# Attention steps of a windowed-attention and expert layer reordered, with the last stores and three expert loads moved

### Which function is being tuned?

```python
# per core: x is 2048 x 1024; 16 heads of 64, 4 key/value groups
q, k = rope(x @ Wq), rope(x @ Wk);  v = x @ Wv
mask = (|i - j| <= 256) | global[i] | global[j]        # 4 global positions
x = layernorm(x + softmax(q k^T / 8 + mask) v @ Wo)    # attention part
w, sel = top_k(x @ gate_w.T, 2);  w = softmax(w)
x = layernorm(x + sum_j w_j * (x @ expert_w[sel_j].T)) # 8 experts of 1024 x 1024
```

### What does the change do?

In each step all value units of a step now run one after the other; the score units of the next steps are spread over the step, with the projection half and the queries between them. Each step has one projection half, and tile 13 is finished inside the steps. The order of ScalarE, VectorE and GpSimd follows. ScalarE issues the last two x1 stores. Expert loads 5, 6 and 7 are issued behind the first four gathers (before, only load 7). The last slot, its store and the last output tile are worked in halves, the last output half stored by ScalarE. The diff, cut to its core:

```diff
+BIAS_AT = {4 + 2 * t: t for t in range(12)} | {27: 12, 28: 13, 30: 14, 31: 15}
+LATE_TILES = {"middle": {28: (12, 0), 29: (13, 0), 30: (13, 1)}, "variance": {29: 12, 30: 13},
+              "transposes": {30: 12, 31: 13}, "gate": {31: 12}}
...
@@ sync_program @@
         x_rows(1)
-        for t in range(NT):
+        for t in range(NT - 2):
             if t < 12:
                 b, turn = TURN["o", t, 1]
                 e.wait_ge(s_wr[b], turn + 1)
-                x_rows(t + 2)
+                x_rows(t + 2 if t < 10 else t + 4)
             if t == 9:
 
                 for b in range(2):
                     e.wait_ge(s_sf[b], bank_uses(24, b))
-                x_rows(14)
-                x_rows(15)
-            if t == 13:
-
-                for b in range(2):
-                    e.wait_ge(s_sf[b], bank_uses(NSTEP, b))
-                e.wait_ge(s_pv, NSTEP)
-                for ex in range(2, 5):
-                    converted_load(ex)
-                b, turn = TURN["o", 13, 1]
-                e.wait_ge(s_wr[b], turn + 1)
-                converted_load(5)
+                x_rows(12)
+                x_rows(13)
             e.wait_ge(s_x1, t + 1)
             e.dma_start(x1_d[128 * t:128 * (t + 1), :], AT[:, 1024 * t:1024 * (t + 1)]).then_inc(s_x1d, 16)
+
+        for b in range(2):
+            e.wait_ge(s_sf[b], bank_uses(NSTEP, b))
+        e.wait_ge(s_pv, NSTEP)
+        for ex in range(2, 5):
+            converted_load(ex)
+
         e.wait_ge(s_x1p, 4)
-        converted_load(6)
-
         e.wait_ge(s_ix, 1)
         for i in range(4):
             e.wait_ge(s_rg[i], 16)
-        converted_load(7)
-        for a in range(NS):
+        for ex in range(5, 8):
+            converted_load(ex)
+        for a in range(NS - 1):
             e.wait_ge(s_yr, a + 1)
             e.dma_start(y_d[128 * a:128 * (a + 1), :], YB[a % 2][:]).then_inc(s_yd[a % 2], 16)
 
-        for t in range(last_beside, NT):
+        for half in range(2):
+            e.wait_ge(s_yr, NS + half)
+            cols = slice(512 * half, 512 * (half + 1))
+            e.dma_start(y_d[128 * (NS - 1):128 * NS, cols], YB[(NS - 1) % 2][:, cols]
+                        ).then_inc(s_yd[(NS - 1) % 2], 16)
+
+        for t in range(last_beside, NT - 1):
             e.wait_ge(s_o, t + 1)
             e.dma_start(out_d[128 * t:128 * (t + 1), :], sums_of(t)).then_inc(s_out[t % 3], 16)
+        e.wait_ge(s_o2, 1)
+        e.dma_start(out_d[128 * (NT - 1):128 * NT, 0:512], sums_of(NT - 1)[:, 0:512]
+                    ).then_inc(s_out[(NT - 1) % 3], 16)
         for i in range(3):
-            e.wait_ge(s_out[i], 16 * len(range(i, NT, 3)))
+            e.wait_ge(s_out[i], 16 * len(range(i, NT, 3)) + (16 if i == (NT - 1) % 3 else 0))
 
...
@@ gpsimd_program @@
-                if u == 1 and i >= 4 and i % 2 == 0:
-                    add_bo((i - 4) // 2)
+                if u == 1 and i in BIAS_AT:
+                    add_bo(BIAS_AT[i])
...
-            if i == 25:
+            if i == 27:
                 b, turn = TURN["q", 3, 7]
                 e.wait_ge(s_wf[b], turn + 1)
                 expert_load(1)
-        for t in range(14, NT):
-            add_bo(t)
...
@@ tensor_program @@
-            if t % 2 == 0 and half == 0:
-                e.wait_ge(s_div, 4 * (t // 2 + 1))
+            e.wait_ge(s_div, 4 * (t // 2 + 1))
...
         for i in range(NSTEP):
-            c, p = i // 8, i % 8
-            mid, end = first_half_at(i)
+            if 0 < i < NSTEP - 1:
+                scores(i + 1, 1)
+            if i + 1 < NSTEP:
+                scores(i + 1, 2)
+            for u in range(UNITS[i]):
+                pv(i, u)
+            if i + 1 < NSTEP:
+                scores(i + 1, 3)
+            pv_globals(i)
+            if i + 1 < NSTEP and UNITS[i + 1] > 4:
+                scores(i + 1, 4)
+            if projection_at(i) is not None:
+                project(*projection_at(i))
+            if i + 2 < NSTEP:
+                scores(i + 2, 0)
+            for t in gates_at(i):
+                gate(t)
+            if transposes_at(i) is not None:
+                row_tile_transposes(transposes_at(i))
+            if global_keys_at(i) is not None:
+                global_keys(*global_keys_at(i))
             if queries_at(i) is not None:
                 queries(*queries_at(i))
-            if mid is not None:
-                project(mid, 0)
-            pv(i, 0)
-            if i + 1 < NSTEP:
-                scores(i + 1, 2)
-            pv(i, 1)
-            if global_keys_at(i) is not None:
-                global_keys(*global_keys_at(i))
-            pv(i, 2)
-            if i + 1 < NSTEP:
-                for u in range(3, UNITS[i + 1]):
-                    scores(i + 1, u)
-            for u in range(3, UNITS[i]):
-                pv(i, u)
-            pv_globals(i)
-            if i + 2 < NSTEP:
-                scores(i + 2, 0)
-                scores(i + 2, 1)
-            if transposes_at(i) is not None:
-                row_tile_transposes(transposes_at(i))
-            if second_half_at(i) is not None:
-                project(second_half_at(i), 1)
-            if gate_at(i) is not None:
-                gate(gate_at(i))
-            if end is not None:
-                project(end, 0)
+            if second_projection_at(i) is not None:
+                project(*second_projection_at(i))
 
...
         late_project(15, 0, 0, NC)
-        late_transposes(13)
+        late_gate(13)
         late_project(15, 1, 0, NC)
-        late_gate(13)
...
+            if a == NS - 1:
+                for half in range(2):
+                    for ci in range(NC):
+                        i = e.matmul(mp[a % 2][:, 512 * half:512 * (half + 1)],
+                                     XGT[a % 2][:, 128 * ci:128 * (ci + 1)],
+                                     EW[:, DynSlice(v + (1024 * ci + 512 * half), 512)],
+                                     start=(ci == 0), stop=(ci == NC - 1))
+                    i.then_inc(s_y, 1)
+                continue
...
@@ scalar_program @@
+        for u in range(2):
+            score_exp(1, u)
         for i in range(NSTEP):
             norm = transposes_at(i)
-            if i > 0:
-                denominators(i - 1)
             if norm is not None:
                 rstd(RL, RL_ST + 16 * (norm % 2), norm + 1)
+            if global_keys_at(i - 1) is not None:
+                global_key_exp(*global_keys_at(i - 1))
             if i + 1 < NSTEP:
-                for u in range(3):
+                for u in range(1 if i > 0 else 2, UNITS[i + 1]):
                     score_exp(i + 1, u)
-            if global_keys_at(i) is not None:
-                global_key_exp(*global_keys_at(i))
-            if i + 1 < NSTEP:
-                for u in range(3, UNITS[i + 1]):
-                    score_exp(i + 1, u)
-        denominators(NSTEP - 1)
-        rstd(RL, RL_ST + 16, 14)
+            denominators(i)
+            if i + 2 < NSTEP:
+                score_exp(i + 2, 0)
+
+        def x1_rows(t):
+            e.wait_ge(s_x1, t + 1)
+            e.dma_start(x1_d[128 * t:128 * (t + 1), :], AT[:, 1024 * t:1024 * (t + 1)]).then_inc(s_x1d, 16)
...
         rstd(RL, RL_ST, 15)
         late_normalise(14)
+        x1_rows(14)
         rstd(RL, RL_ST + 16, 16)
         late_columns(14)
+        x1_rows(15)
...
-            e.copy(YB[a % 2][:], mp[a % 2][:]).then_inc(s_yr, 1)
+            if a < NS - 1:
+                e.copy(YB[a % 2][:], mp[a % 2][:]).then_inc(s_yr, 1)
+                return
+            e.copy(YB[a % 2][:, 0:512], mp[a % 2][:, 0:512]).then_inc(s_yr, 1)
+            e.wait_ge(s_y, NS + 1)
+            e.copy(YB[a % 2][:, 512:1024], mp[a % 2][:, 512:1024]).then_inc(s_yr, 1)
...
+        e.wait_ge(s_o, NT)
+        e.dma_start(out_d[128 * (NT - 1):128 * NT, 512:1024], sums_of(NT - 1)[:, 512:1024]
+                    ).then_inc(s_out[(NT - 1) % 3], 16)
...
@@ vector_program @@
-            mid, _ = first_half_at(i)
-            _, end = first_half_at(i - 1)
             norm, var = transposes_at(i), variance_at(i)
+            for t in gates_at(i - 1):
+                gate_choice(t)
             if transposes_at(i - 1) is not None:
                 columns_copy(transposes_at(i - 1))
-            if gate_at(i - 1) is not None:
-                gate_choice(gate_at(i - 1))
             if i > 0:
                 divide(i - 1)
-            if second_half_at(i - 1) is not None:
-                projected(second_half_at(i - 1), 1)
-            if end is not None:
-                projected(end, 0)
+            if second_projection_at(i - 1) is not None:
+                projected(*second_projection_at(i - 1))
+            if global_keys_at(i - 1) is not None:
+                global_key_mask(*global_keys_at(i - 1))
+            if queries_at(i - 1) is not None:
+                query_rope(*queries_at(i - 1))
             if norm is not None:
                 x1_normalise(norm)
```

(130 more changed lines are left out.)

### What does the profiler show before the change?

The page is one execution under the profiler, slowest core; times in us unless marked ns, Lnnn a source line. Parts: engine busy times, 40 slices in busy tenths (PEclk is TensorE's granted clock), DMA queues, the critical chain, the costliest instruction groups (busy, mean ns, idle before and its releaser), DMA issues.

```text
span 530.9 us, 13526 instructions; the slowest of 8 cores (522.5 to 530.9 us)
## 1 busy us (share of the span) xinstructions
PE 451.9 (85%) x5485; PEld 242.4 (46%) x5485; DVE 336.5 (63%) x677; ACT 263.5 (50%) x382; POOL 260.4 (49%) x226
## 2 busy tenths in 40 slices
PE   0899989999989998999999896329999999999940
PEld 0656744444444444444544453314555555555510
DVE  8386867577677785976856567811121667666784
ACT  0124248867666675767778753002232344544553
POOL 8201014877757675667578581042225365455320
PEclk9999899999999999999999997559999999999985
DMA  8999933997969696925949219977446688898573
GB/s 129 177 190 189 184 106 42 120 128 133 120 126 131 139 114 133 191 71 66 165 146 196 71 60 312 295 285 278 143 137 200 182 286 268 265 286 266 203 256 131
DMA packets 27059, 91.83 MB, mean 173 GB/s; under 512 B 3376, under 2 KB 3764, under 8 KB 26104
## 3 DMA queue, kind: packets, MB, share of 16 engines
q0 software_dynamic: 12304, 44.87, 46.5%
q1 hardware_dynamic: 12968, 39.81, 22.7%
q10 hardware_dynamic: 1728, 6.29, 3.9%
HBM read 94.38 MB, written 35.39 MB: 244 GB/s over the span
## 4 chain that ended last, share of the span: by engine, by line
PE 70%; ACT 11%; DMA 10%; DVE 5%; issue 2%; POOL 1%; POOLq 0%
PE mp L1045 25%; PE wb L728 19%; ACT ES L1066 10%; PE sp L764 6%; PE pv L786 5%; DMA x1s<-AT 4%; PE mp_t L1028 3%; DMA XB<-xfm 3%; PE wb L735 2%; PE pv L791 2%; PE wb L691 2%; PE wt L833 1%; PE mp L958 1%; DMA XG<-x1s,RI 1%; PE wb L704 1%
## 5 line engine op out<-in xcount | busy, mean ns | idle before, releaser
L611 POOL TENSOR_TENSOR ES<-ES,CB 128x512 bf16<-128x512 bf16 (+1 forms) x88 | 125.6, 1437 | 130.3 <-ACT ES L1066 130.3
L1066 ACT ACTIVATE ES<-sp 128x1024 bf16<-128x1024 f32 (+1 forms) x152 | 144.8, 996 | 64.9 <-PE sp L764 63.6
L1045 PE MATMUL mp<-EW,XGT 128*128 x624 | 142.1, 381 | 0.1
L1172 ACT CAST YB<-mp 128x1024 bf16<-128x1024 f32 x39 | 39.5, 1013 | 116.2 <-PE mp L1045 115.8
L1045 PEld LDWEIGHTS mp<-EW,XGT 128*128 128x128 bf16 x624 | 59.8, 98 | 65.8 <-issue 1.9
L1671 DVE COPY XGT<-mp_t 128x1024 bf16<-128x1024 bf16 x39 | 27.0, 692 | 83.1 <-PE mp_t L1028 77.4
L637 POOL DMA_INDIRECT XG<-x1s,RI x39 | 37.1, 952 | 84.8 <-PE mp_t L1028 53.1
L764 PE MATMUL sp<-QP,KB 64*128 64x512 bf16 (+1 forms) x352 | 58.4, 349 | 9.8 <-ACT ES L1066 8.8
L786 PE MATMUL pv<-ES,VB 128*32 128x256 bf16 (+1 forms) x1408 | 57.2, 258 | 1.4 <-issue 1.3
L728 PE MATMUL wb<-WO,AT 128*64 128x512 bf16 x448 | 53.1, 379 | 1.4 <-DVE AT L1421 1.4
L728 PE MATMUL wb<-XB,WQ 128*64 128x512 bf16 x384 | 45.6, 380 | 1.2 <-issue 1.2
(11 more groups left out here) (201 smaller groups left out, 610.0 us busy)
## 6 DMA issues: line engine op xcount, KB each, us to landing
ewb<-ewt POOLq DMA_DIRECT2D x6, 2048.0 KB, 24.4
EW<-ewb SPq DMA_DIRECT2D x6, 2048.0 KB, 23.5
ys<-YB SPq DMA_DIRECT2D x39, 256.0 KB
XR<-xstd SPq DMA_DIRECT2D x16, 512.0 KB, 7.5
out<-ZA ACTq DMA_DIRECT2D x12, 512.0 KB
XB<-xfm POOLq DMA_DIRECT2D x8, 512.0 KB, 23.9
x1s<-AT SPq DMA_DIRECT2D x16, 256.0 KB, 7.4
EW<-ewt POOLq DMA_DIRECT2D x2, 2048.0 KB, 18.9
```

The lines of the kernel that those rows point to most:

```text
L611: e.tensor_tensor(v, v, bc(CB[:, mask:mask + 1], mdims), ALU.mult).then_inc(s_mask, 1)
L1045: i = e.matmul(mp[a % 2][:, 512 * half:512 * (half + 1)], XGT[a % 2][:, 128 * ci:128 * (ci + 1)], EW[:, DynSlice(v + (1024 * ci + 512 * ha ...
L1066: e.activation(dst, src, AF.Exp, scale=0.125).then_inc(s_sr[n % 2], 1)
L1172: e.copy(YB[a % 2][:], mp[a % 2][:]).then_inc(s_yr, 1)
```

### How fast was the old version?

| what | value |
|---|---|
| time, median of 3 | 531.73 us (lowest 531.03) |
| profiled execution | 532.68 us, span 530.9 us |
| busy, share of the span | TensorE 85%, VectorE 63%, ScalarE 50%, GpSimd 49% |
| TensorE busy from 100 to 325 us (in the steps) | 210.6 of 225 us, granted clock 1.00 |
| granted clock by fortieths, 27th to 30th | 0.9, 0.7, 0.5, 0.5 |
| chain that ended last | TensorE 70%, ScalarE 11%, DMA 10%, VectorE 5% |

### What did the forecast say?

The prediction took TensorE as the limit in the attention steps, its longest wait being for ScalarE's exp. It summed 531.7 - 8 - 3 - 2 + 6 - 2 to about 523 us, said 524 for small new waits, range 514 to 533.

### Faster or slower?

Change in run time: +3.1%.

| | before | after |
|---|---|---|
| time, median | 534.4 us | 550.4 us |
| ratio, 95% interval | | 1.031 (1.020 to 1.042) |
| spans of the eight cores | 522.5 to 530.9 us | 531.5 to 549.1 us |
| TensorE busy, slowest core | 451.9 us | 453.1 us |

A forecast was written before the change was run, and what follows sets the result against it.

The forecast's parts named there:

- Result stores behind the loads, +6: In the slots: three loads, about 24 us, delay the third result copy up to 12 us; half booked, 6 us lost.
- Steps, -8: In the attention steps: spreading score units among other matmuls removes TensorE's whole wait for ScalarE's exp, 8 us gained.
- Last x1 store, -3: Behind the steps: issued from ScalarE's queue, the last x1 store lands before the slot index, 3 us gained.
- Gathers beside no load, -2: First gather, 6.9 us beside expert 6's load: with that load held back, 2 us gained.
- End in halves, -2: At the kernel's end: last result stored and finished in halves, about 2 us off the tail.

### Why was the prediction wrong?

The forecast was 524 us, 514 to 533; the measured time is 550.4 us. Two steps of it failed: a gain of 8 us in the attention steps, which came out as a loss of 6, and a loss of 6 us for result stores behind expert loads, which came out as 13.

**The main cause of the measured loss** is that expert loads 5, 6 and 7 now stand in SyncE's queue in front of the first result stores, where one load stood before. ScalarE's third copy needs the first store landed, and TensorE's fifth slot needs that copy. The store took 20.5 us, and TensorE stood for 9.8 to 13.4 us on each core, then went on at a lowered clock (mean granted clock 0.59 over the next 7 us on the slowest core). With loads 5 and 6 alone put back ahead of the gathers the changed kernel took 532.7 us, which is 17.7 us less and 1.002 (0.998 to 1.006) times the kernel before. The moved loads and x1 stores in the old kernel, with its old steps, cost 11 us (543.4 against 532.2 us), and storing the first four results of the changed kernel from ScalarE's queue won back 8.7 (541.7 us).

**Result stores behind the loads, +6.** The mechanism was right and the term was mis-sized. The prediction put three loads at 24 us and the third result copy up to 12 us late, then booked half, since the loads it had measured shared their time with x1 stores. The three loads and the first store took 25.5 us on the slowest core, and slots and end took 188.2 us, where the same kernel with loads 5 and 6 put back took 174.8: 13.4 us. The three new loads shared the engines too, with gathers and results, so there was no ground to halve. And the wait was followed by a slow start, which the term did not have: the next slot's products took 6.3 us, not 3.5.

**Steps, -8.** The prediction took TensorE's whole wait for ScalarE's exp, 8 us, off the steps. This step failed, in sign: they took 241.7 us at the median, not 235.7. The wait for the exp did fall, from about 9 us to 2.6. But "the work itself stays, and VectorE and GpSimd have room" left out two waits that a shorter step meets:

- Waits of TensorE that no other engine ends. The long ones end 2 to 3 us behind the start of a 16 KB packet in the DMA queue of kind "instruction"; they sum to 1.9 to 12.8 us per core, and the steps grow with them from 234.5 to 249.8 us. With the weight conversions taken out of the steps all cores took 230.3 to 232.7 us, and the old order 234.0, against 241.7 and 235.7 at the median with them. So the conversions cost the new order 10 us and the old one 2. That TensorE waits for its instructions is read from the times of the packets.
- VectorE at the end of the steps. Where queries and global keys have run out, from step 25 on, the steps are short, and the division waits its turn behind the sums and statistics of the projected rows. The value products wait 6.8 us for the division, at most 0.2 before. With the conversions out of the way, on the core with the shortest steps of each order, the first 24 intervals between steps came down from 190.1 to 177.3 us, more than the 8 us taken off, and the last seven went up from 42.9 to 51.9, of which 2.6 is work moved there. The cause at the end was read from the trace, not tried by itself.

Even with no conversions beside them the steps gained 2 us, not 8.

**Last x1 store, -3.** The store was to land before the slot index once ScalarE issued it. It does, but the gain was taken too large. Before, the store was 2 to 3 us late behind the index on half of the cores only; from the last value products to the first gather the old kernel took 32.3 us at the median and 31.0 at best, and with the old steps and the moves alone it is 31.0 to 31.4 on all cores. That is 1.3 us. In the changed kernel the stretch is 32.9: the store landed at 347.4 us on the slowest core, well before the index at 355.1, and the way to the index grew. The prediction took the difference from one core, the slowest.

**Gathers beside no load, -2.** Right, and a little small: from the first gather to the first transposes 6.9 us came down to 3.5 at the median.

**End in halves, -2.** Right in sign, a little large: from the last product to the end the median core took 20.9 us before and 19.7 after.

**Not foreseen:** the first value products start 2.7 us earlier (76.2 to 73.5 us); the reason was not looked for.

With the loads put back, what is left is the exchange, at the medians of the eight cores: 2.5 us won ahead of the steps, 6 lost in them, 0.9 lost up to the first gather, 2.3 won on the gathers, 1.3 in the slots and at the end, so no change that can be measured.

### What carries over to other kernels?

A transfer moved behind a wait moves in front of whatever its queue holds next: list what follows it in that queue, count the bytes ahead of the first small store, and book that time in full, less the slack that the buffers give, as here with two of them. When a step is tightened, ask of every supplier of the step, instruction fetch included, whether it kept up only because of the old waits. Bulk transfers of no urgency may do better where TensorE's instructions are few and long; here only the steps without them were measured, not a kernel that gains by it. Compare all cores stretch by stretch, since the slowest core alone mixes what every core pays with what chance hands to one.

### What did the runs show of the hardware?

- TensorE can stand still with no engine to wait for, it seems for its own instructions. Their packets are 16 KB, 46 in a run; with conversions of weights on the DMA engines TensorE stood for up to 3.65 us in the changed kernel and went on 2 to 3 us behind the start of such a packet, and with the conversions out of the steps these waits came to 1.5 us a core at most. After 3.4 us of standing still the clock fell to 1.2 GHz (mean granted clock 0.66 over the next 5 us), and a projection half took 3.52 us and not 1.9. The Trainium skill, page "Runtime: NRT & Kernel Launch", section "Instruction fetch mechanics", has instructions refilled in 16 KiB blocks and the cost of crossing a block mostly hidden. The packet size agrees with the trace; "mostly hidden" holds for the old order (0.2 to 4.7 us in all per core), and, if these waits are that cost, the measurement decides against it for the new one (1.9 to 12.8 us).
- Changing between score matmuls (64 rows) and value matmuls (32 columns) costs about 0.1 us each time; with four more changes in a step, middle steps grew by 0.4 us. The Trainium skill, page "TensorEngine Tiling (Array Packing)", section "Key Properties", says that changing the tiling mode drains TensorE; the 0.1 us in the trace agrees with that.
- A 256 KB store took 20.5 us behind three 2 MB loads in one queue and 14.2 us beside them from another, each on the slowest core: a second queue helps, but it isn't a way past.
